# Resident experts in four loops, and GpSimd's row gathers paced by the experts

**Trace summary.** The page is one execution under the profiler, slowest core; times in us unless marked ns, Lnnn a source line. Parts: engine busy times, 40 slices in busy tenths (PEclk is TensorE's granted clock), DMA queues, the critical chain, the costliest instruction groups (busy, mean ns, idle before and its releaser), DMA issues. The chain is left out here.

```text
span 3343.6 us, 37533 instructions
## 1 busy us (share of the span) xinstructions
PE 2405.5 (72%) x11996; PEld 1832.7 (55%) x11996; DVE 1637.1 (49%) x3136; ACT 677.7 (20%) x983; POOL 1710.9 (51%) x1746
## 2 busy tenths in 40 slices
PE   2788888888887568699998884998999899200008
PEld 2677777777776346466666553565556556200006
DVE  8666666666665357466778882000000000002884
ACT  1122222222221123132332221111111111000005
POOL 0677777777776000122322133777777777774311
PEclk8899999999999799799999896999999999655559
DMA  5744444444444312210110104223223322214316
GB/s 188 228 130 133 130 131 132 130 133 130 129 133 111 121 58 64 81 51 32 45 51 26 51 11 89 55 55 67 48 54 61 61 54 55 38 17 179 94 51 259
DMA packets 226186, 306.46 MB, mean 92 GB/s; under 512 B 96274, under 2 KB 167720, under 8 KB 224330
## 3 DMA queue, kind: packets, MB, share of 16 engines
q0 software_dynamic: 68416, 133.35, 16.5%
q1 hardware_dynamic: 109530, 115.05, 11.2%
q10 hardware_dynamic: 48176, 57.28, 5.2%
HBM read 228.20 MB, written 77.32 MB: 91 GB/s over the span
## 5 line engine op out<-in xcount | busy, mean ns | idle before, releaser
L1942 POOL DMA_INDIRECT er<-row_dram,gi x784 | 739.9, 944 | 257.6 <-issue 214.3
L406 POOL DMA_INDIRECT xg<-xn_dram,gidx x784 | 741.7, 946 | 239.7 <-issue 234.6
L430 PE MATMUL ps_e<-we,eaT 65*128 65x256 f32 x1568 | 410.2, 407 | 78.1 <-DVE msg L553 69.5
L1996 PE MATMUL ps_em<-xT,ew 128*128 128x512 f32 (+1 forms) x832 | 373.1, 608 | 122.4 <-DMA xT<-x3T_dram 122.4
L2064 DVE TENSOR_TENSOR eo<-ps_en,eb_r 128x1024 f32<-128x1024 f32 (+1 forms) x52 | 60.5, 1163 | 768.8 <-PE ps_en L2005 768.8
L449 PEld LDWEIGHTS ps_a<-inwin,msg 128*128 128x128 f32 x3136 | 412.8, 205 | 15.9 <-ACT msg L473 3.7
L449 PE MATMUL ps_a<-inwin,msg 128*128 128x128 f32 x3136 | 412.4, 289 | 3.3 <-ACT msg L473 3.3
L553 DVE TENSOR_TENSOR msg<-ps_e,xg 128x1024 f32<-128x1024 f32 x196 | 238.8, 1219 | 279.5 <-DMA xg<-xn_dram,gidx 279.5
L430 PEld LDWEIGHTS ps_e<-we,eaT 65*128 65x128 f32 x1568 | 296.1, 199 | 144.1 <-DVE msg L553 102.1
L473 ACT ACTIVATE msg<-msg 128x1024 f32<-128x1024 f32 x196 | 207.1, 1057 | 796.7 <-DVE msg L553 764.1
L2225 PE MATMUL ps_c<-eo,dgm 128*128 128x256 f32 x294 | 68.0, 388 | 394.3 <-ACT dgm L2181 390.6
(11 more groups left out here) (288 smaller groups left out, 2680.1 us busy)
## 6 DMA issues: line engine op xcount, KB each, us to landing
eaT<-in_eaT SPq DMA_DIRECT2D x98, 256.0 KB, 3.9
eo_dram<-eo ACTq DMA_DIRECT2D x48, 512.0 KB, 3.0
eo<-eo_dram SPq DMA_DIRECT2D x12, 2048.0 KB, 15.2
xg<-xn_dram,gidx POOLq DMA_INDIRECT x784, 2.9
er<-row_dram,gi POOLq DMA_INDIRECT x784
xm<-xm_dram SPq DMA_DIRECT2D x24, 512.0 KB, 4.1
erow<-none ACTq DMA_DIRECT2D x1, 10240.0 KB
erow<-er SPq DMA_DIRECT2D x196, 40.0 KB, 1.5
```

The costliest lines, as they stand in the source:

```text
L406: pool.indirect_dma_start(xg[:, q, b, :], None, M["xn_dram"], bass.IndirectOffsetOnAxis(ap=gidx[:, q, b:b + 1], axis=0)).then_inc(s_g[q][b ...
L430: t = pe.matmul(ps_e[h][:, b * D:(b + 1) * D], eaT[:, q, h * HB + b, :], we[:, :], start=True, stop=True)
L1942: pool.indirect_dma_start(er[:, r, b, :], None, M["row_dram"], bass.IndirectOffsetOnAxis(ap=gi[:, r, b:b + 1], axis=0)).then_inc(s_get[r], 16)
L1996: m = pe.matmul(ps_m[c][:, 0:w], w1[:, e, k, c * P:(c + 1) * P], xT[:, b, k, 0:w], start=(k == 0), stop=(k == KD - 1))
```

**Starting point.**

| what | value |
|---|---|
| median of three runs | 3349.97 us (3346.55 to 3351.14) |
| profiled execution, its own time | 3345.44 us |
| its span | 3343.6 us |
| granted TensorE clock, mean | 0.874 |
| TensorE matmul busy | 2405.5 us (72%) |
| VectorE busy | 1637.1 us (49%) |
| GpSimd busy | 1710.9 us (51%) |

**Computes.**

```python
xn = layernorm(x)
msg = relu(xn[src] + edge_attr @ We + be); z = xn + segment_sum(msg, dst)
x = x + layernorm(relu(relu(z @ W1 + b1) @ W2 + b2) + xn) + mixer(xn)
y = layernorm(x)
h = y @ W_gat; alpha = edge softmax over (a_src[src] + a_dst[dst])
scores = layernorm(segment_sum(h[src] * alpha, dst) + b_gat).mean over heads
w = softmax of the top 2 of 4 scores
out = x + sum over e of w_e * (gelu(y @ eW1[e] + eb1[e]) @ eW2[e] + eb2[e])
```

**Change tried.** The second pass of moments leaves the first stage: its statistics are taken one tile per pass in the windows, and aggregated at the mixer's start. GpSimd's first 16 window gathers come before the all-reduce of a flag. The mixer's weights are loaded during the windows, the node stage's during the mixer, into one shared piece of SBUF. A sorting step in the mixer moves ahead of the key maxima. The transposed activations stay in SBUF throughout. The experts run expert by expert over all groups, in four loops, each behind its own weights; a round of GpSimd's gathers waits for a count that starts at four and rises by one with each expert unit. The core of the diff:

```diff
-                act.wait_ge(s_var, 2)
-                act.activation(std[:, :], mv[:, :, 1], ACT.Sqrt, bias=eps[:, 0:1]).then_inc(s_std, 1)
...
-                moments(xn)
-                c.done(nc.vector.tensor_copy(stat[:, :, 0], mv[:, :, 0]))
-                c.last()
-                dve.sem_inc(s_var, 1)
-                dve.wait_ge(s_std, 2)
-                c.done(nc.vector.reciprocal(stat[:, :, 1], std[:, :]))
-                c.last()
-                newton(stat[:, :, 1])
...
+        res = ctx.enter_context(ExitStack())
+        M["zT"] = res.enter_context(nc.sbuf_tensor("zT_all", [P, KD, AGR], F32))
...
+                sp.dma_start(M["wx"][:, :, :], A["WxT"].rearrange("(k p) n -> p k n", p=P)).then_inc(s_mixw, 16)
+                for name in ("bx", "l1w", "l1b"):
+                    sp.dma_start(M[name][:, :], A[name]).then_inc(s_mixw, 16)
+                sp.wait_ge(s_blank, 2)
+                for a in range(0, P, HD):
+                    sp.dma_start(M["wkv"][a:a + HD, a:a + HD], A["WkT"]).then_inc(s_mixw, 16)
+                    sp.dma_start(M["wkv"][a:a + HD, P + a:P + a + HD], A["WvT"]).then_inc(s_mixw, 16)
+                    sp.dma_start(M["wq"][a:a + HD, a:a + HD], A["WqT"]).then_inc(s_mixw, 16)
+                sp.wait_ge(s_mixw, 16 * (4 + 3 * P // HD))
...
-                pool.wait_ge(s_far, 1)
-                nc.gpsimd.partition_all_reduce(far[:, 1:2], far[:, 0:1], P, bass.bass_isa.ReduceOp.max).then_inc(s_most, 1)
...
-                with pool.Fori(0, S1 // 2) as i:
+                for q in range(2):
+                    gather(0, q)
+                pool.wait_ge(s_far, 1)
+                nc.gpsimd.partition_all_reduce(far[:, 1:2], far[:, 0:1], P, bass.bass_isa.ReduceOp.max).then_inc(s_most, 1)
+                with pool.Fori(1, S1 // 2) as i:
                     for q in range(2):
                         gather(i, q)
...
+                def stage(q):
+
+                    nc.vector.tensor_copy(gidx[:, q, :], M["src1"][:, q * B:q * B + B]).then_inc(s_gi, 1)
+
+                stage(0)
+                stage(1)
...
+                        if q == 0:
+                            nc.vector.bn_stats(M["bst"][:, bass.ds(i, 1), :].rearrange("p t s -> p (t s)"),
+                                               M["xn"][:, bass.ds(i, 1), :].rearrange("p t d -> p (t d)")).then_inc(s_stat, 1)
...
-                sp.dma_start(wx[:, :, :], A["WxT"].rearrange("(k p) n -> p k n", p=P)).then_inc(s_w, 16)
-                for t, name in ((bx, "bx"), (l1w, "l1w"), (l1b, "l1b")):
-                    sp.dma_start(t[:, :], A[name]).then_inc(s_w, 16)
-                sp.wait_ge(s_z, 1)
-                for a in range(0, P, HD):
-                    sp.dma_start(wkv[a:a + HD, a:a + HD], A["WkT"]).then_inc(s_bd, 16)
-                    sp.dma_start(wkv[a:a + HD, P + a:P + a + HD], A["WvT"]).then_inc(s_bd, 16)
-                    sp.dma_start(M["wq"][a:a + HD, a:a + HD], A["WqT"]).then_inc(s_bd, 16)
+                for name, of in (("gw1", "gW1"), ("gw2", "gW2"), ("wo", "WoT"), ("mw1", "mW1T"), ("mw2", "mW2T"), ("wgat", "Wgat")):
+                    sp.dma_start(M[name][:, :, :], A[of].rearrange("(k p) n -> p k n", p=P)).then_inc(s_nodew, 16)
+                for name in ("gb1", "l2w", "l2b", "mb1"):
+                    sp.dma_start(M[name][:, :], A[name]).then_inc(s_nodew, 16)
+                for name in ("gb2", "bo", "mb2", "gg", "gb"):
+                    sp.dma_start(M[name][:, :], A[name].partition_broadcast(P)).then_inc(s_nodew, 16)
+                for c, name in enumerate(("asrc", "adst")):
+                    sp.dma_start(M["att"][:, c, :], A[name].rearrange("h e -> (h e)").partition_broadcast(P)).then_inc(s_nodew, 16)
...
-                act.dma_start(M["zT_dram"], M["zT"][:, :, 0:NP]).then_inc(s_zst, 16)
+                act.wait_ge(s_root, NT)
+                nc.scalar.activation(std[:, :], stat[:, :, 1], ACT.Sqrt, bias=M["eps"][:, 0:1]).then_inc(s_std, 1)
...
+                r = Chain(dve, s_root)
+                v, root = stat[:, :, 1], sq[:, :]
+                for t in range(NT):
+                    r.done(nc.vector.bn_aggr(stat[:, t, :], M["bst"][:, t, :]))
+                dve.wait_ge(s_std, 1)
+                r.done(nc.vector.reciprocal(std[:, :], std[:, :]))
+                r.done(nc.vector.tensor_scalar(v, v, EPS, -0.5, ALU.add, ALU.mult))
+                r.last()
+                r.done(nc.vector.tensor_tensor(root, std[:, :], std[:, :], ALU.mult))
+                r.last()
+                r.done(nc.vector.tensor_tensor(root, root, v, ALU.mult))
+                r.last()
+                r.done(nc.vector.scalar_tensor_tensor(stat[:, :, 1], root, 1.5, std[:, :], ALU.add, ALU.mult))
...
                     normal_next()
+                    while_first(i)
                     full = P if T == G else LAST
                     for c in range(KD):
                         dve.wait_ge(s_k, KD * i + (c + 1))
                         nc.vector.tensor_reduce(kt[0:full, c, :], ps_k[0:full, 0:T, :].rearrange("p t s -> p s t"), AX.X, ALU.max).then_inc(s_kr, 1)
                         dve.wait_ge(s_kr, KD * i + (c + 1))
                         nc.vector.tensor_tensor(kmax[0:full, c, :], kmax[0:full, c, :], kt[0:full, c, :], ALU.max).then_inc(s_km, 1)
-                    while_first(i)
...
-                pe.wait_ge(s_w, 16 * 17)
...
-                    pe.wait_ge(s_sT[b], j * 16 + 16)
                     pe.wait_ge(s_ge, KH * i)
                     for o in range(KD):
                         for k in range(KD):
-                            m = pe.matmul(ps_m[o][:, 0:w], gw1[:, k, o * P:(o + 1) * P], sT[:, b, k, 0:w], start=(k == 0), stop=(k == KD - 1))
+                            m = pe.matmul(ps_m[o][:, 0:w], gw1[:, k, o * P:(o + 1) * P], M["zT"][:, k, i * (G * P):i * (G * P) + w], start=(k == 0), stop=(k == KD - 1))
...
-                    act.wait_ge(s_st[b], 16 * j)
                     for k in range(KD):
-                        m = nc.scalar.activation(x3T[:, b, k, 0:w], ps_a[:, k, 0:w], ACT.Copy)
+                        m = nc.scalar.activation(M["zT"][:, k, i * (G * P):i * (G * P) + w], ps_a[:, k, 0:w], ACT.Copy)
                     m.then_inc(s_x3c, 1)
-                    act.wait_ge(s_x3c, i + 1)
-                    act.dma_start(M["x3T_dram"][:, :, bass.ds(i * (G * P), w)], x3T[:, b, :, 0:w]).then_inc(s_st[b], 16)
...
+        s_pace = sem("s_pace4")
+        AHEAD = 4
+        s_w = [sem(f"s_w4{e}") for e in range(NE)]
...
                 with pool.Fori(0, last) as j:
+
+                    pool.wait_ge(s_pace, j + 1)
+                    pool.sem_inc(s_go, 1)
                     for r in range(R):
                         gather(j, r)
...
+                def up(u, e, at, w, first=False):
+
+                    for c in range(KE):
+                        if not first:
+                            pe.wait_ge(s_ge, (u - 1) * KE + (c + 1))
+                        for k in range(KD):
+                            m = pe.matmul(ps_m[c][:, 0:w], w1[:, e, k, c * P:(c + 1) * P], xT[:, k, at], start=(k == 0), stop=(k == KD - 1))
+                        m.then_inc(s_m, 1)
+
+                def down(u, e, b, T):
+
+                    pe.wait_ge(s_ge, u * KE + KE)
+
+                    pe.wait_ge(s_e, u + 1)
+                    for t in range(T):
                         for c in range(KE):
-
-                            n = (e - 1) * KE + c + 1
-                            pe.wait_ge(s_ge, i * (NE * KE) + n if e else i * (NE * KE))
-                            for k in range(KD):
-                                m = pe.matmul(ps_m[c][:, 0:w], w1[:, e, k, c * P:(c + 1) * P], xT[:, b, k, 0:w], start=(k == 0), stop=(k == KD - 1))
-                            m.then_inc(s_m, 1)
-
-                    def down(e):
-                        pe.wait_ge(s_ge, i * (NE * KE) + (e + 1) * KE)
-
-                        pe.wait_ge(s_e, i * NE + max(e - 1, 0))
-                        for t in range(T):
-                            for c in range(KE):
-                                m = pe.matmul(ps_n[e % 2][:, t, :], hid[:, e % 2, c, t * P:(t + 1) * P], w2[:, e, c, :], start=(c == 0), stop=(c == KE - 1))
-                        m.then_inc(s_n[b], 1)
-
-                    pe.wait_ge(s_x[b], j * 16 + 16)
-                    up(0)
-                    for e in range(NE):
-                        if e + 1 < NE:
-                            up(e + 1)
-                        down(e)
-
-                over_groups(pe, group)
+                            m = pe.matmul(ps_n[b][:, t, :], hid[:, b, c, t * P:(t + 1) * P], w2[:, e, c, :], start=(c == 0), stop=(c == KE - 1))
+                    m.then_inc(s_n, 1)
...
+                def at(i):
+                    return slice(i * W, i * W + W)
+
+                tail = slice(NG * W, NG * W + P)
+                pe.sem_inc(s_n, 2)
+                pe.wait_ge(s_w[0], 48)
+                up(0, 0, at(0), W, first=True)
```

(155 more changed lines are left out.)

86 lines of the change are left out of this document (17 added, 69 removed).

**Estimate beforehand.** The prediction took the start of GpSimd's unbroken gathers to set the windows and the expert stretch, with the gain at the joints: -25, -15, -15, -13 and -2 us sum to -70 us, giving 3280 us, range 3258 to 3312 us.

**Outcome.** New time over old: 0.9737, so faster.

The changed kernel takes 3261.52 us (3258.11 to 3263.19) where the kernel before takes 3349.33 us beside it: a ratio of 0.9737, with 0.9726 to 0.9748 as the 95% interval. The forecast was 3280 us, with a range from 3258 to 3312 us. The profiled execution of the changed kernel spans 3258.2 us.

What follows compares the result with a forecast made beforehand.

Steps and rivals of the forecast that it cites:

- The sum of -70 us: Whole kernel: gains of 25, 15, 15, 13 and perhaps 2 us, with the expert stage at no change.
- The experts and the pacing change nothing, since GpSimd's gathers end the stage: Expert stage: TensorE finishes earlier but off the path, and the new wait almost never holds a round; no change.
- the way to a slower time, rounds held by slow experts: Expert stage: at 24 us a unit, 49 rounds stretch by some 196 us, to near 3475 us; slower 0.04.
- The first stage without its second moments, and gathers that don't wait for the all-reduce: -25 us: First stage and windows: some 11 us of moments end last, about 14 us of the first gather's wait go; -25 us.
- GpSimd's start sets the windows' start: Windows: the start of GpSimd's unbroken gathers sets the stretch; about 14 us of the first gather's wait go.
- The mixer's weights loaded early, against a wait of 27.4 us for small loads: -15 us: Mixer's start: TensorE's 27.4 us wait for weights gives way to about 10 us of moments' aggregation and root; -15 us.
- The sorting level ahead of the key maxima fills part of VectorE's 51.0 us of waiting: -15 us: Mixer: the sorting level, moved ahead, fills part of VectorE's 51.0 us of waiting for ps_k; -15 us.
- Node weights loaded a stage ahead: -13 us: Node stage: it no longer waits 16.5 us for weights; -13 us.
- Dropped stores and reloads: -2 us: Stores and reloads that the change drops: perhaps -2 us.

**Why the forecast of 3280 us held, and where its sum was off.**

The time came out at 3261.5 us, 88 us less than before: inside the range of 3258 to 3312 us, though near its lower end. The gain came from where it was expected, outside the experts. With the weight loads, the first stage's second moments, the all-reduce ahead of the gathers and the sorting level of the mixer all put back, and the experts' loops, the pacing and the resident activations kept, the kernel took 3330.7 us: 69 of the 88 us were lost again. The largest part lies at no stage's start: the sorting level moved ahead of the key maxima, one line inside the mixer's first pass, is worth 33.2 us (3294.7 us with that line alone put back). The weight loads are worth 20.2 us (3281.7 us with them alone put back). By subtraction some 16 us are left for the first stage and the early gathers, which no run put back alone. Most of what is not among the 69 us is the store of the transposed activations that the resident activations made needless: 13.6 us at the mixer's start, and with that store put back beside the late loads the kernel took 3297.9 us instead of 3281.7. The experts' new order gave nothing: with the old order put back the time was 3261.7 us. The sum of -70 us was 18 us short, and its terms were less good than the total.

- *The experts and the pacing change nothing, since GpSimd's gathers end the stage.* Right. 784 gathers took 977.7 us from first to last in both kernels; TensorE began its last expert matmul 273 us before the last gather instead of 164, to no effect. That it is done earlier goes with the resident activations, without which TensorE had waited 122.4 us for activations from DRAM, and not with the order: with the old order it was done no later. The wait for the experts' count held GpSimd for 0.6 us in the whole stage, so the way to a slower time, rounds held by slow experts, was never near: 52 units took some 698 us, 13.4 us each, where a round takes 20.
- *The first stage without its second moments, and gathers that don't wait for the all-reduce: -25 us.* Measured -16.1 us, with some 3 us of scatter from trace to trace. Both savings came: the stage starts 12.4 us earlier and its first gather 27.0 us earlier. The step that failed is that GpSimd's start sets the windows' start. ScalarE's first activation came only 9.9 us earlier, at 97.8 us, because ScalarE issues a 10 MB clear first, until 97.6 us; the gathers wait for indices that the windows hand on, and their 25th came 17.1 us earlier. With the all-reduce moved behind the gathers the time did not fall (3263.1 us), and GpSimd waited 10.6 us for indices instead. That the activation waits for the issue is read from all eight traces, in which it follows by 0.2 us; no run moved the clear. The Trainium skill, "Perfetto Trace Analysis", section "What 'DMA-bound' means", names an issuing engine whose track is solid with DMA slices as one of the things that can bind a DMA-bound kernel; the 31.3 us of issue here agree.
- *The mixer's weights loaded early, against a wait of 27.4 us for small loads: -15 us.* Measured -16.4 us, but mostly for another reason, so that the term came out near is luck. With the loads put back at the mixer's start the first transpose came 2.8 us later, not 16; only with the 6.4 MB store of the transposed activations put back as well did it come after 24.7 us. The store that the resident activations made needless crowded 16 loads: most took 1.0 to 1.1 us to issue beside it and 0.42 us without. The Trainium skill, "DMA: Bandwidth & Descriptors", section "Issuing engines are not separate DMA queues", says that transfers of different issuing engines share the same 16 DMA engines; the two runs agree.
- *The sorting level ahead of the key maxima fills part of VectorE's 51.0 us of waiting: -15 us.* Measured -30.9 us, and 33.2 us with that line alone put back. The move was right and the size off, because the sum took a part of VectorE's idle time, of which 34 us went and 17.0 us stayed. The wait to look at was TensorE's for the normalised tile y, 27.4 us in 11 turns, which the profile before gave: the level stood in the ring y, transposes, products, maxima, level, y. Behind y it runs beside the transposes and products instead, and TensorE's wait for y is gone after the pass's start; its wait for the maxima grew only from 11.0 to 17.9 us.
- *Node weights loaded a stage ahead: -13 us.* Measured -16.2 us; with the loads put back the stage's start took 22.6 us again, against 6.1.
- *Dropped stores and reloads: -2 us.* The dropped store shows above, at the mixer's start. The node stage's body, where the reloads went, took 8.2 us less (686.8 us, against 695.0 before), but the runs do not put that down to the reloads. TensorE's busy time for the same 2494 matmuls there (up to the stage's last VectorE instruction) fell with it, from 598.2 to 589.3 us, at a mean granted clock of 0.95 instead of 0.93. In two runs without the reloads the body stayed long: 691.3 us with the loads, moments, all-reduce and sorting level put back, TensorE busy 594.3 us, and 693.2 us with loads and store put back, TensorE busy 596.8 us; in the other four it took 686.7 to 687.9 us. So the body's length goes with TensorE's busy time, and why the granted clock differed stays open. So do the 2.4 us that the last stages took longer.

**What to carry to other kernels.**

Where one engine goes through a stage without waiting for the others, as GpSimd did in the expert stage, making the work beside it faster buys nothing; look at what stands between the stages and at the rings inside the others. A wait put down to the last of many small loads asks for a look at what large transfer is in flight beside them: here, dropping that one was worth more than moving the mixer's loads. In a ring between two engines, take the wait of the engine that lacks its input, and ask which work in the ring could stand beside it. Where one engine starts a stage earlier, look at the first instruction of each of the others: here ScalarE's issue of a clear took part of the gain back.

**What the runs showed of the hardware.**

- A 10 MB clear issued by ScalarE kept ScalarE from its first activation for the length of the issue: 28.9 and 29.0 us in the two traces where the first gathers came late, 31.3 to 32.9 us in the six where they ran beside it.
- Ahead of GpSimd's first all-reduce stands a gap of 6 to 7 us in which the trace shows no instruction: 6.04 us in the changed kernel, where it came after the first 16 gathers (6.07 to 6.91 in the four other traces with that order), 6.06 us where it came after the last gather. In the kernel before, GpSimd had waited 13.8 us for the flag, and the all-reduce followed it by 0.14 us with no such gap. The Trainium skill, "GPSIMD Engine Reference", section "2.1 Instruction dispatch", gives about 6 us for the first call of a freshly loaded kernel, with nothing visible in the profile; the gaps agree with it in size.
- Most of the mixer's small loads took 0.42 us to issue on SyncE while the DMA engines moved 135 GB/s (the loads put back alone), and 1.0 to 1.4 us while they moved 318 to 327 GB/s with the 6.4 MB store among the transfers (the store put back as well, and the kernel before).
